# The last stage of a mixture-of-experts kernel: last groups of 2, 2, 2, 1 and 1 tiles, and the shift of the normalisation formed on GpSimd

## What was changed

The last two groups of four are split into groups of 2, 2, 2, 1 and 1 tiles, so there are 19 groups. The buffers are indexed by tile instead of by group. The shift leaves VectorE: GpSimd forms minus the mean in one operation and multiplies it by the reciprocal in a second, each on as many columns as the group has tiles. Both stand in GpSimd's list in the turn after the group's sum, behind the next group's sum.

```diff
--- before.py
+++ after.py
@@ -1698,23 +1698,31 @@
             brows = sbt("e_brows", [NR, P])
             bcols = sbt("e_bcols", [P, NR])
             CG = 4
-            GROUPS = TILES // CG
-            ys = arena3[:, :].rearrange("p (g v d) -> p g v d", v=CG, d=D)
-            yb = arena2[:, 0:TILES * D].rearrange("p (g v d) -> p g v d", v=CG, d=D)
+            widths = [CG] * 14 + [2, 2, 2, 1, 1]
+            GROUPS = len(widths)
+            first_tile = [sum(widths[:g]) for g in range(GROUPS + 1)]
+            assert first_tile[GROUPS] == TILES
+            ys = arena3[:, :].rearrange("p (t d) -> p t d", d=D)
+            yb = arena2[:, 0:TILES * D].rearrange("p (t d) -> p t d", d=D)
             c_st = sbt("c_stats", [P, 2, CG, 6])
             c_mv = sbt("c_mv", [P, GROUPS, CG, 2])
             c_rs = sbt("c_rs", [P, GROUPS, CG])
             c_sd = sbt("c_sd", [P, GROUPS, CG])
             c_sh = sbt("c_shift", [P, GROUPS, CG])
+            c_nm = sbt("c_minus", [P, GROUPS, CG])
             s_in = [sem(f"c_in{g}") for g in range(GROUPS)]
-            (s_ys2, s_st, s_var, s_sd, s_rs, s_sh, s_yna, s_ot, s_out) = (
-                sem("c_" + n) for n in ("ys", "st", "var", "sd", "rs", "shift", "yna", "ot", "out"))
-            first_v = choice[0:TOKENS].rearrange("(u v s p) d -> s u p v d", v=CG, s=STEPS, p=P)
-            other_v = choice[TOKENS:2 * TOKENS].rearrange("(u v s p) d -> s u p v d", v=CG, s=STEPS, p=P)
-            out_v = out.rearrange("(u v) (s p) d -> s u p v d", v=CG, p=P)
+            (s_ys2, s_st, s_var, s_nm, s_sd, s_rs, s_sh, s_yna, s_ot, s_out) = (
+                sem("c_" + n) for n in ("ys", "st", "var", "minus", "sd", "rs", "shift", "yna", "ot", "out"))
+            first_v = choice[0:TOKENS].rearrange("(b s p) d -> s p b d", s=STEPS, p=P)
+            other_v = choice[TOKENS:2 * TOKENS].rearrange("(b s p) d -> s p b d", s=STEPS, p=P)
+            out_v = out.rearrange("b (s p) d -> s p b d", p=P)
+
+            def of_group(g):
+                return slice(first_tile[g], first_tile[g + 1])
 
             def part(v_, g):
-                return v_[g // 2, g % 2]
+                step, b = divmod(first_tile[g], SEQS)
+                return v_[step][:, b:b + widths[g], :]
 
             def in_turn(steps, stages):
 
@@ -1765,12 +1773,12 @@
                     sp.wait_ge(s_scat[n % RING], 16 * blocks_upto(n))
 
                 def load(g):
-                    sp.dma_start(ys[:, g], part(first_v, g)).then_inc(s_in[g], 16)
-                    sp.dma_start(yb[:, g], part(other_v, g)).then_inc(s_in[g], 16)
+                    sp.dma_start(ys[:, of_group(g)], part(first_v, g)).then_inc(s_in[g], 16)
+                    sp.dma_start(yb[:, of_group(g)], part(other_v, g)).then_inc(s_in[g], 16)
 
                 def store(g):
                     need(sp, s_ot, g)
-                    sp.dma_start(part(out_v, g), ys[:, g]).then_inc(s_out, 16)
+                    sp.dma_start(part(out_v, g), ys[:, of_group(g)]).then_inc(s_out, 16)
                 in_turn(GROUPS, [(0, load), (8, store)])
                 sp.wait_ge(s_out, 16 * GROUPS)
 
@@ -1798,8 +1806,17 @@
 
                 def both(n):
                     g.wait_ge(s_in[n], 32)
-                    g.tensor_tensor(ys[:, n], ys[:, n], yb[:, n], ALU.add).then_inc(s_ys2, 1)
-                in_turn(GROUPS, [(0, both)])
+                    g.tensor_tensor(ys[:, of_group(n)], ys[:, of_group(n)], yb[:, of_group(n)], ALU.add).then_inc(s_ys2, 1)
+
+                def minus_mean(n):
+                    need(g, s_var, n)
+                    g.tensor_scalar(c_nm[:, n, 0:widths[n]], c_mv[:, n, 0:widths[n], 0], -1.0, None, ALU.mult).then_inc(s_nm, 1)
+
+                def shift(n):
+                    need(g, s_nm, n)
+                    need(g, s_rs, n)
+                    g.tensor_tensor(c_sh[:, n, 0:widths[n]], c_nm[:, n, 0:widths[n]], c_rs[:, n, 0:widths[n]], ALU.mult).then_inc(s_sh, 1)
+                in_turn(GROUPS, [(0, both), (1, minus_mean), (1, shift)])
 
             @block.tensor
             def _(pe):
@@ -1862,12 +1879,14 @@
 
                 def rooted(g):
                     need(a, s_var, g)
-                    a.activation(c_sd[:, g, :], c_mv[:, g, :, 1], ACT.Sqrt, bias=eps[:, 0:1]).then_inc(s_sd, 1)
+                    w = widths[g]
+                    a.activation(c_sd[:, g, 0:w], c_mv[:, g, 0:w, 1], ACT.Sqrt, bias=eps[:, 0:1]).then_inc(s_sd, 1)
 
                 def normal(g):
                     need(a, s_sh, g)
-                    for i in range(CG):
-                        ins = a.activation(ys[:, g, i, :], ys[:, g, i, :], ACT.Identity, bias=c_sh[:, g, i:i + 1], scale=c_rs[:, g, i:i + 1])
+                    for i in range(widths[g]):
+                        t = first_tile[g] + i
+                        ins = a.activation(ys[:, t, :], ys[:, t, :], ACT.Identity, bias=c_sh[:, g, i:i + 1], scale=c_rs[:, g, i:i + 1])
                     ins.then_inc(s_yna, 1)
                 in_turn(GROUPS, [(0, rooted), (1, normal)])
 
@@ -1901,26 +1920,23 @@
                 def moments(g):
                     need(v, s_var, g, 2)
                     need(v, s_ys2, g)
-                    for i in range(CG):
-                        ins = v.bn_stats(c_st[:, g % 2, i, :], ys[:, g, i, :])
+                    for i in range(widths[g]):
+                        ins = v.bn_stats(c_st[:, g % 2, i, :], ys[:, first_tile[g] + i, :])
                     ins.then_inc(s_st, 1)
 
                 def combined(g):
                     need(v, s_st, g)
-                    for i in range(CG):
+                    for i in range(widths[g]):
                         ins = v.bn_aggr(c_mv[:, g, i, :], c_st[:, g % 2, i, :])
                     ins.then_inc(s_var, 1)
 
                 def inverse(g):
                     need(v, s_sd, g)
-                    v.reciprocal(c_rs[:, g, :], c_sd[:, g, :]).then_inc(s_rs, 1)
-                    need(v, s_rs, g)
-                    v.scalar_tensor_tensor(out=c_sh[:, g, :], in0=c_mv[:, g, :, 0], scalar=-1.0, in1=c_rs[:, g, :],
-                                           op0=ALU.mult, op1=ALU.mult).then_inc(s_sh, 1)
+                    v.reciprocal(c_rs[:, g, 0:widths[g]], c_sd[:, g, 0:widths[g]]).then_inc(s_rs, 1)
 
                 def add_x1(g):
                     need(v, s_yna, g)
-                    v.tensor_tensor(ys[:, g], ys[:, g], x1[:, CG * g:CG * (g + 1), :], ALU.add).then_inc(s_ot, 1)
+                    v.tensor_tensor(ys[:, of_group(g)], ys[:, of_group(g)], x1[:, of_group(g), :], ALU.add).then_inc(s_ot, 1)
                 in_turn(GROUPS, [(0, moments), (1, inverse), (0, combined), (2, add_x1)])
```

## The computation

```python
def _layernorm(x, axis=-1, eps=1e-05):
    m = jnp.mean(x, axis=axis, keepdims=True)
    v = jnp.var(x, axis=axis, keepdims=True)
    return (x - m) / jnp.sqrt(v + eps)

x = L0_attn_x                                     # (8, 1024, 128)
x = x + _layernorm(_L0_attn_ref(_layernorm(x), ...))
x = x + _layernorm(_L0_ffn_ref(_layernorm(x), ...))
# _L0_ffn_ref ends with:
#   gated = out * disp_g.reshape(E, cap, 1)
#   y = jnp.zeros((N, Dm), x.dtype).at[disp_tok].add(gated.reshape(E * cap, Dm))
```

## Baseline

| what | value |
|---|---|
| measured time, median of 3 runs | 919.88 us (919.34 to 920.45) |
| the profiled execution, its own time | 919.38 us |
| its span, first to last instruction | 917.7 us |
| mean granted TensorE clock | 0.843 |
| busy over the span: PE, DVE, ACT, POOL | 75%, 66%, 54%, 50% |
| first load of the combining issued | 868.70 us |
| first sum on GpSimd starts | 872.66 us |
| last sum on GpSimd starts | 904.52 us |
| last addition of the residual (0.69 us) starts | 913.48 us |
| load of 256 KB, store of 256 KB, issue to landing, median | 4.9 us, 4.5 us |

### Profiler output for the unedited kernel

The page is one execution under the profiler, slowest core; times in us unless marked ns, Lnnn a source line. Parts: engine busy times, 40 slices in busy tenths (PEclk is TensorE's granted clock), DMA queues, the critical chain, the costliest instruction groups (busy, mean ns, idle before and its releaser), DMA issues. The chain is left out here.

```text
span 917.7 us, 14203 instructions
## 1 busy us (share of the span) xinstructions
PE 689.7 (75%) x3692; PEld 494.7 (54%) x3692; DVE 608.4 (66%) x2121; ACT 492.2 (54%) x1204; POOL 462.3 (50%) x590
## 2 busy tenths in 40 slices
PE   7556999999999995799989823528398887879300
PEld 3324677777777773698989713414254444445100
DVE  7755999999999982699989847679312111111087
ACT  4764566666667664687867413416244333334156
POOL 7502576666667663233434340000467777777562
PEclk8775999999999998699999855555599999999755
DMA  9920000000000001400000008200213122221197
GB/s 210 392 93 1 1 1 1 1 2 1 1 1 2 1 1 48 137 1 2 2 1 1 1 0 148 39 0 0 76 43 96 50 72 75 71 75 48 58 300 225
DMA packets 67914, 52.35 MB, mean 57 GB/s; under 512 B 7416, under 2 KB 61736, under 8 KB 67584
## 3 DMA queue, kind: packets, MB, share of 16 engines
q1 hardware_dynamic: 62000, 41.09, 16.1%
q0 software_dynamic: 5120, 10.37, 4.0%
q10 hardware_dynamic: 720, 0.05, 0.1%
HBM read 27.52 MB, written 24.18 MB: 56 GB/s over the span
## 5 line engine op out<-in xcount | busy, mean ns | idle before, releaser
L817 DVE SCALAR_TENSOR_TENSOR s_cv<-s_pU,tap_w,s_cv 128x256 f32<-128x256 f32 x384 | 159.6, 478 | 20.0 <-ACT s_cv L761 19.5
L1785 POOL DMA_INDIRECT arena<-token_rows,token_of x80 | 81.1, 1014 | 127.7 <-issue 127.1
L1897 DVE TENSOR_TENSOR arena<-e_pB,e_gate 128x384 f32<-128x384 f32 (+2 forms) x24 | 14.5, 602 | 122.3 <-PE e_pB L1835 122.3
L1793 POOL DMA_INDIRECT choice_rows<-arena,choice_of x80 | 79.6, 995 | 31.1 <-issue 22.6
L1850 ACT ACTIVATE e_h<-e_pH,e_bcols 128x384 f32<-128x384 f32 (+2 forms) x96 | 58.6, 616 | 63.8 <-PE e_pH L1819 61.3
L637 POOL TENSOR_TENSOR s_xa<-s_xt,arena 128x512 f32<-128x512 f32 x32 | 34.4, 1075 | 103.1 <-ACT s_xt L779 103.1
L666 PE MATMUL s_pU<-arena,w_in 128*128 128x262 f32 x256 | 72.5, 408 | 11.5 <-DVE s_cv L817 8.2
L761 ACT ACTIVATE s_cv<-s_pU,tap_b,tap_w 128x256 f32<-128x256 f32 x128 | 65.8, 560 | 28.1 <-PE s_pU L666 27.4
L1819 PE MATMUL e_pH<-e_xgT,e_w 128*128 128x384 f32 (+2 forms) x192 | 79.8, 563 | 0.0
L1827 PE MATMUL e_pO<-e_h,e_w 128*128 128x384 f32 (+2 forms) x192 | 72.7, 522 | 0.4 <-ACT e_oT L1857 0.4
L1287 PE MATMUL m_pH<-m_hT,w_m 128*128 128x256 f32 x256 | 64.7, 398 | 2.1 <-ACT m_h L1172 1.5
(11 more groups left out here) (290 smaller groups left out, 1867.2 us busy)
## 6 DMA issues: line engine op xcount, KB each, us to landing
choice_rows<-zrow SPq DMA_DIRECT2D x16, 512.0 KB, 10.1
arena<-choice_rows SPq DMA_DIRECT2D x32, 256.0 KB, 4.9
token_rows<-arena SPq DMA_DIRECT2D x8, 520.0 KB, 11.4
n_x<-in_L_attn_x_dram SPq DMA_DIRECT2D x8, 512.0 KB, 7.5
arena<-in_L_attn_x_dram SPq DMA_DIRECT2D x8, 512.0 KB, 4.4
e_w<-in_L_ffn_W_dram SPq DMA_DIRECT2D x16, 256.0 KB, 3.2
out_dram<-arena SPq DMA_DIRECT2D x16, 256.0 KB, 4.5
decay_rows<-arena SPq DMA_DIRECT2D x2, 1024.0 KB, 4.8
```

The source lines that it names most:

```text
L817: v.scalar_tensor_tensor(out=by_tile(cv[:, p % 2, m, :]), in0=columns(m)[:, :, tap:tap + P], scalar=tap_w[:, m, tap:tap + 1], in1=by_tile( ...
L1785: g.indirect_dma_start(xg[:, n % RING, i, :], None, table, bass.IndirectOffsetOnAxis(ap=token_of[:, c:c + 1], axis=0), bounds_check=TOKENS ...
L1793: g.indirect_dma_start(choice, bass.IndirectOffsetOnAxis(ap=choice_of[:, c:c + 1], axis=0), yo[:, n % RING, i, :], None, bounds_check=2 * ...
```

## On the chip

Slower: a run takes 1.6% more time than it did.

| | before | with the change |
|---|---|---|
| measured time, median | 919.86 us (918.81 to 921.88) | 934.19 us (933.11 to 936.61) |
| ratio | | 1.0155, 95% interval 1.0142 to 1.0168 |
| profiled execution: time, span | 919.38, 917.7 us | 933.63, 931.9 us |
| first sum of the combining starts | 872.66 us | 870.95 us |
| fourteenth sum starts (after the first) | 899.74 us (27.08) | 909.90 us (38.95) |

The kernel became slower by 14.3 us. Counted from the first sum, the stage became 15.9 us longer: 11.9 us up to the fourteenth sum, 0.5 us less from there to the last addition, and 4.6 us more behind that addition. In the profiled execution the first sum came 1.7 us earlier than before, so the span grew by 14.2 us only.

A forecast was written before the change was run, and what follows sets the result against it. A GpSimd-VectorE loop of 3.05 us a turn, above the transfers' 2.39, was to bound the closing stage: fourteenth sum 911.1, last sum ending 921.8, then 1.9 work and 3.4 store, span 927.1; time 929.2 us, range 923.5 to 933.

The forecast's parts named there:

- the loads set the pace before: In the closing stage before the change, each sum on GpSimd is released by a load, 2.39 us apart.
- GpSimd waited for nothing of VectorE: In the closing stage before the change, GpSimd has no wait for VectorE, which runs more than one group behind.
- the 2.39 us between sums: Spacing of GpSimd's sums before the change, read from starts at 902.13 and 904.52 us and taken as the transfers' pace.
- The shift that it took from VectorE: Work the change removes from VectorE in the closing stage, put at 0.16 to 0.63 us a group.
- the loop closes, with a turn of 3.05 us: In the closing stage, GpSimd's sums and shifts and VectorE's moments and reciprocals wait on each other, 3.05 us a turn.
- 0.5 of exclusion: Part of the turn: VectorE's residual addition and GpSimd's next sum exclude each other, adding about 0.5 us.
- the fourteenth sum would come 38.4 us after the first: At turns of 3.05 us, the closing stage's fourteenth sum starts at 911.1 us, where it stood at 899.74.
- the five narrow groups would need 10.3 us: The last five groups take turns of 3.0, 2.1, 2.1, 1.8 and 1.3 us; the last sum starts near 921.4 us.
- 1.9 us of work and a small store of 3.4 us: Behind the last sum: statistics to addition of one tile, 1.9 us, then a store, about 3.4; span ends near 927.1.

## Looking back

### Why the kernel became slower, and where the prediction fell short

The main cause is a closed loop between two engines that each issue in order. In GpSimd's list the shift of group n-1 stands in front of the sum of group n+1; the shift waits for the reciprocal of n-1, VectorE issues that reciprocal behind the moments of n, and these wait for the sum of n. So no sum can start before VectorE has taken the moments of the one before, and the turns, 2.08 us on average up to the fourteenth sum before the change, when loads released the sums, became 3.00 us (in the later half of the stage 2.39 became 3.08). That is 11.9 of the 15.9 us by which the stage became longer, counted from its first sum. With the shift back on VectorE and the narrow groups kept, the kernel took 918.3 us; with the same operations on the same engines as the change, only spread over more turns (both operations of the shift, the normalisation and the residual each one turn later than they were), it took 922.9 us, 4.1 more than the kernel before measured beside it, and the fourteenth sum came 26.9 us after the first, against 27.1 before and 38.95 with the change. So up to the fourteenth sum the time was lost by the place of the operations in the lists and not by the operations themselves. They were not free: in that version VectorE was busy 10.00 and GpSimd 9.67 of 10 us in the middle of the stage.

Point by point, what the prediction had said:

- That the loads set the pace before, and that GpSimd waited for nothing of VectorE. Right as to the sums: 16.8 us of GpSimd's waits were for loads and none for VectorE. But the 2.39 us between sums that it read held only for the last seven groups; from the second sum to the ninth it was 1.8 us. And VectorE was the full engine, busy 9.86 of 10 us: from the third group on it waited for no sum, and the chain that ended last runs almost wholly through its operations from 876.7 to 910 us. The shift that it took from VectorE had lasted 0.16 to 0.83 us, not 0.63 at most. The sum of the forecast rests on none of the three, as the loop is slower than the loads and than VectorE's own work.
- That the loop closes, with a turn of 3.05 us (sum, hand-over, 0.78 from moments to reciprocal, the reciprocal, 0.3 for hand-over and shift, 0.5 of exclusion). Right: 3.08 us. The share of the exclusion shows in the sum itself, 1.74 us beside a residual addition and 1.26 without; the two turns without one took 2.55 and 2.62 us. Of this the Trainium skill, "SBUF — State Buffer", section "SBUF: two separate sides", says that the access which VectorE and GpSimd share is an exclusive lock held for a whole instruction. The trace agrees in kind: the sum that started 0.05 us behind a residual addition of 0.66 us took 0.48 us longer, where a wait to the end of that addition would be 0.61. With the loop opened this was still there (minus the mean took 0.66 instead of 0.21 us, the residual addition 1.01 instead of 0.66). It did not delay the fourteenth sum, though both engines were then busy nearly all the time.
- That the fourteenth sum would come 38.4 us after the first. Right: 38.95 us.
- That the five narrow groups would need 10.3 us from the fourteenth to the last sum. Measured: 11.1 us (909.90 to 921.01), an undersized term by 0.8 us. Most of it is one turn, that of the first group of two: 2.65 us against 2.1. Its shift, of a group of four, fell beside a wide residual addition and took 0.38 instead of 0.20 us. A narrow turn still has every hand-over of a wide one, and so splitting helped nothing in the loop: with the shift on GpSimd and groups of four the kernel took 932.3 us, 1.9 us less than with the narrow ones.
- That behind the last sum 1.9 us of work and a small store of 3.4 us would follow, 5.3 us in all, so that the span ends with the store. This is the step that failed: it took the last store for the end and had no term for GpSimd's drain, the closing instruction that GpSimd runs behind its last operation. The work took 2.3 us and the store landed 1.6 us later, at 925.4 us, but the stage could close only when GpSimd's drain was over, at 930.9 us. From the end of the last sum (921.46) to the end of the span it was 10.4 us, 5.1 more than the prediction's term. The time was 934.19 us instead of 929.2, above the upper bound of 933. Two smaller misses nearly cancelled, which is luck: the turns up to the last sum took 1.3 us more than forecast (50.1 against 48.7 us from the first sum), and the first sum came 1.7 us earlier than in the trace from which the forecast counted.

The drain explains the rest of the loss. It ended 7.9 us behind GpSimd's last operation, before and with the change. In the kernel before, GpSimd stopped 11.9 us before the end and the drain was hidden (over at 913.7 us, while the last store landed at 916.5); the change gave GpSimd a part in the very last group and laid it bare. With nothing added to the old kernel but one clearing of a column on GpSimd, 0.1 us long, behind the last residual addition, the time rose from 919.9 to 924.5 us. In the old trace it ended 3 us too early to matter, and so it was not in the chain of waits that ended last.

The two parts together account for the result: 11.9 us of pace and 4.6 us between last addition and end, less 0.5 us between, are the 15.9 us, up to rounding; the narrow groups alone changed nothing that can be told from no change (ratio 0.9990, interval 0.9973 to 1.0007).

### What to carry to other kernels

Before an operation moves to another in-order engine, write down for each engine what stands in front of what, and follow the waits around: a small operation put behind work of turn n+1 and waiting for a result formed behind work of turn n ties both engines to one pace, however short it is; here one turn more of lag for the product alone gave back 5.7 of the 14.3 us, and one turn more for both operations of the shift, for the normalisation and for the residual opened the loop. In the profile the loop showed as two engines that each waited once a turn for the other (1.23 and 1.01 us), with neither full (6.19 and 6.44 of 10 us). And look at what an engine still has to do after its last operation, at the close of a stage: here GpSimd stopped early and hid 7.9 us of closing, of which some 5 came bare when it was given work in the last group.

### What the runs showed of the hardware that I had not expected

GpSimd's drain at the end of this stage lasted 7.9 us after its last operation in every run without an early drain; in this stage GpSimd had issued 80 gathers and 80 scatters itself. It made no difference whether the last scatter lay 38 us or 57 us ahead of that last operation. With a drain put right behind the last scatter, GpSimd started its first sums 8.02 us after it, and the drain at the end took 0.29 us. At the four earlier stages of the kernel before, where GpSimd issues no DMA, the drains took 0.44 to 1.37 us. That the DMAs which GpSimd issues leave this work behind fits all of these numbers, but no run left the scatters out, so it is not shown.

In the kernel before, the sums stood 1.8 us apart from the second to the ninth and 2.39 us later, when stores shared the queue with the loads; the sums of the version with the stages spread over more turns stood 2.12 us apart from the fifth to the thirteenth, with GpSimd waiting for no load, and reached the fourteenth group at the same time (26.93 against 27.08 us). The pace of the sums at one place is thus not the pace of the stage.
